# Issuing the transposes of the second layer norm one token tile later, behind the next tile's output projection

### Which function is being tuned?

```python
x = x + attention(layernorm(x))          # ends with  out @ Wo, Wo 2048 x 2048
...
def _layernorm(x, axis=-1, eps=1e-5):
    m = jnp.mean(x, axis=axis, keepdims=True)
    v = jnp.var(x, axis=axis, keepdims=True)
    return (x - m) / jnp.sqrt(v + eps)
...
mixed = jnp.einsum('btd,rde->bte', x, factors)   # factors 8 x 2048 x 2048
mixed = mixed / math.sqrt(rank) + bias
...
x = x + ffn(layernorm(x))
```

### What was edited?

The transposes, copies and store of a tile move into a function emit_trW. It is called for tile t-1 behind the 64 matmuls of tile t and ahead of that tile's residual add and statistics; the last tile is done behind the loop. What is computed, and with how many instructions, stays as it was. The waits stay too, but point to the tile of the function's argument. The matmuls of tile t+1 still wait for the copies of tile t-1 (evict_at), whose half of PSUM they use.

```diff
+        ln2_at = {}
+
+        def emit_trW(tt):
+            bi = tt % 2
+            ps = psA if tt % 2 == 0 else psB
+            for g in range(4):
+                gs = 512 * (g % 2)
+                tw = [(c_ln2, ln2_at[tt])]
+                if g < 2:
+                    tw.append((c_r1, r1_at[tt]))
+                else:
+                    tw.append((c_trF_ev, c_trF_ev.n - 1))
+                for j in range(4):
+                    blk = g * 4 + j
+                    E("tensor", ... e.matmul(
+                        out=ps[:, gs + j * 128:gs + (j + 1) * 128],
+                        lhsT=ln2w[bi][:, blk * 128:(blk + 1) * 128], rhs=ident[:],
...
+                E("scalar", ... e.activation(
+                    out=ln2ts[bi][:, g * 512:(g + 1) * 512], in_=ps[:, gs:gs + 512],
+                    func=AF.Copy),
+                  waits=evw, inc=c_trF_ev)
+            trFw_at[tt] = c_trF.n
+            evict_at[tt] = c_trF_ev.n
+            E("scalar", ... e.dma_start(
+                out=ln2t_s[tt], in_=ln2ts[bi][:]),
...
         for tt in range(NT):
...
                     first = False
+            if tt >= 1:
+                emit_trW(tt - 1)
             E("vector", lambda e, bi=bi, ps=ps: e.tensor_add(
                 out=r1_sb[bi][:], in0=ps[:, :], in1=x_re[bi][:]),
...
               inc=c_ln2)
-            for g in range(4):
...
-            l2w_at[tt] = c_l2w[bi].n
+            ln2_at[tt] = c_ln2.n
+        emit_trW(NT - 1)
```

More of the change, by code:

```diff
@@ L1020, in _emit_seq @@
         evict_at = {}
+        ln2_at = {}
[11 more added lines that the diff above has]
+                    blk = g * 4 + j
+                    E("tensor", lambda e, blk=blk, gs=gs, j=j, bi=bi, ps=ps: e.matmul(
+                        out=ps[:, gs + j * 128:gs + (j + 1) * 128],
+                        lhsT=ln2w[bi][:, blk * 128:(blk + 1) * 128], rhs=ident[:],
+                        start=(j == 0), stop=(j == 3)),
+                      waits=(tw if j == 0 else []),
+                      inc=(c_trF if j == 3 else None))
+                evw = [(c_trF, c_trF.n)]
+                if g == 0 and tt >= 2:
+                    evw.append((c_l2w[bi], l2w_at[tt - 2]))
+                E("scalar", lambda e, g=g, gs=gs, bi=bi, ps=ps: e.activation(
+                    out=ln2ts[bi][:, g * 512:(g + 1) * 512], in_=ps[:, gs:gs + 512],
[3 more added lines that the diff above has]
+            evict_at[tt] = c_trF_ev.n
+            E("scalar", lambda e, tt=tt, bi=bi: e.dma_start(
+                out=ln2t_s[tt], in_=ln2ts[bi][:]),
+              waits=[(c_trF_ev, c_trF_ev.n)], inc=c_l2w[bi], inc_amt=16)
+            l2w_at[tt] = c_l2w[bi].n
         for tt in range(NT):
```

### What does the profiler show before the change?

The page is one execution under the profiler, slowest core; times in us unless marked ns, Lnnn a source line. Parts: engine busy times, 40 slices in busy tenths (PEclk is TensorE's granted clock), DMA queues, the critical chain, the costliest instruction groups (busy, mean ns, idle before and its releaser), DMA issues.

```text
span 7357.7 us, 67817 instructions; the slowest of 8 cores (7307.3 to 7357.7 us)
## 1 busy us (share of the span) xinstructions
PE 4321.1 (59%) x23712; PEld 1936.2 (26%) x23712; DVE 1229.5 (17%) x2164; ACT 1665.4 (23%) x3289; POOL 209.6 (3%) x300
## 2 busy tenths in 40 slices
PE   3664666565656636656646636666666666365566
PEld 1321222222222212222213313222222323122222
DVE  1221311111112110000012213212212112000000
ACT  2231222222222213320013221232232232133000
POOL 0000000000000000000000000000000000000000
PEclk8776766676776766877767668767766777687777
DMA  4002176767630042232241021000000000522322
GB/s 85 32 29 25 43 139 134 143 132 140 135 74 21 18 106 86 86 118 85 84 109 35 29 21 43 19 17 24 19 17 24 19 17 15 134 86 86 122 85 85
DMA packets 299615, 500.59 MB, mean 68 GB/s; under 512 B 141345, under 2 KB 227617, under 8 KB 262433
## 3 DMA queue, kind: packets, MB, share of 16 engines
q0 software_dynamic: 88704, 199.77, 14.8%
q1 hardware_dynamic: 188066, 220.44, 9.4%
q10 hardware_dynamic: 22528, 76.04, 2.6%
HBM read 418.59 MB, written 117.44 MB: 73 GB/s over the span
## 4 chain that ended last, share of the span: by engine, by line
PE 54%; ACT 14%; DMA 11%; DVE 9%; issue 7%; another core or an unknown queue 2%; ACTq 1%; SPq 1%; POOL 0%; DVEq 0%; POOLq 0%
PE psA L905 6%; PE psA L637 6%; PE psA L379 6%; PE psA L1174 3%; PE psB L1174 3%; PE psA L1037 3%; PE psB L1037 3%; DMA stage_w_u<-wkvb 3%; DMA ln2T_u<-ln2t_s 3%; PE psB L868 3%; PE psB L873 3%; ACT ptpool L885 3%; PE psA L505 2%; PE psB L379 2%
## 5 line engine op out<-in xcount | busy, mean ns | idle before, releaser
L885 ACT ACTIVATE ptpool<-psB 128x512 bf16<-128x512 f32 (+3 forms) x1280 | 632.4, 531 | 755.9 <-PE psB L873 746.5
L868 PE MATMUL psB<-QnT_u,KnT_u 128*128 128x512 bf16 (+3 forms) x1280 | 514.6, 412 | 305.0 <-ACT ptpool L885 304.9
L905 PE MATMUL psA<-ptpool,Vh_u 128*128 128x512 bf16 (+3 forms) x1280 | 457.7, 406 | 279.8 <-DVE ptpool L892 222.7
L873 PE MATMUL psB<-QpeTa_u,kpeT_aug 66*128 66x512 bf16 (+3 forms) x1280 | 536.7, 419 | 111.0 <-DMA QpeTa_u<-sb_st 111.0
L637 PE MATMUL psA<-qa_nT,wqbnh_u 128*128 128x512 bf16 x1536 | 416.3, 441 | 187.7 <-DVE otst_u L964 150.0
L379 PE MATMUL psA<-wa_bf,ln1T_u 128*128 128x512 bf16 x1536 | 489.4, 434 | 58.6 <-DVE ln1T_u L352 47.5
L892 DVE TENSOR_TENSOR ptpool<-ptpool,maskT 128x128 bf16<-128x128 bf16 x512 | 115.4, 225 | 1740.8 <-ACT ptpool L885 1740.8
L1037 PE MATMUL psA<-wo_bf_u,OT_wo_u 128*128 128x512 bf16 x1024 | 257.9, 419 | 174.6 <-DMA wo_bf_u<-wo 174.6
L905 PEld LDWEIGHTS psA<-ptpool,Vh_u 128*128 128x128 bf16 x1280 | 131.8, 103 | 683.1 <-issue 666.6
L637 PEld LDWEIGHTS psA<-qa_nT,wqbnh_u 128*128 128x128 bf16 x1536 | 166.5, 110 | 448.9 <-issue 334.5
L505 PE MATMUL psA<-wqbpe_bf,qa_nT 128*128 128x512 bf16 x768 | 169.7, 385 | 163.5 <-ACT wqbpe_bf L489 163.5
(11 more groups left out here) (152 smaller groups left out, 4699.8 us busy)
## 6 DMA issues: line engine op xcount, KB each, us to landing
acc_f<-fac POOLq DMA_DIRECT2D x128, 1024.0 KB, 8.4
xs_u<-x SPq DMA_DIRECT2D x32, 1024.0 KB, 5.2
xre_u<-x SPq DMA_DIRECT2D x32, 1024.0 KB, 4.9
r_s<-r1sb_u ACTq DMA_DIRECT2D x32, 1024.0 KB, 3.9
r1f_u<-r_s SPq DMA_DIRECT2D x32, 1024.0 KB, 6.8
out<-outsb_u SPq DMA_DIRECT2D x32, 1024.0 KB, 4.7
stage_w_u<-wqb SPq DMA_DIRECT2D x32, 768.0 KB, 5.0
stage_w_u<-wkvb SPq DMA_DIRECT2D x64, 256.0 KB, 3.1
```

What stands on the lines that cost most here:

```text
L868: E("tensor", lambda e, hb=hb, kt=kt, q0=q0, wd=wd, boff=boff: e.matmul(out=psB[:, boff:boff + wd], lhsT=KnT[hb][:, kt * 128:(kt + 1) * 12 ...
L873: E("tensor", lambda e, hb=hb, kt=kt, q0=q0, wd=wd, boff=boff: e.matmul(out=psB[:, boff:boff + wd], lhsT=kpeT_aug[:, kt * 128:(kt + 1) * 128],
L885: E("scalar", lambda e, q0=q0, wd=wd, boff=boff, pto=pto: e.activation(out=ptpool[:, pto + q0:pto + q0 + wd], in_=psB[:, boff:boff + wd], ...
L905: E("tensor", lambda e, hb=hb, kt=kt, q0=q0, wd=wd, pto=pto: e.matmul(out=psA[:, q0:q0 + wd], lhsT=Vh[hb][:, kt * 128:(kt + 1) * 128], rhs ...
```

### How fast was the old version?

| | before |
|---|---|
| time, median of 2 runs | 7452.62 us (7409.93 to 7495.31) |
| time of the profiled execution | 7359.25 us |
| span of its slowest core (core 3) | 7357.7 us |
| spans of the 8 cores | 7307.3 to 7357.7 us |
| TensorE matmul busy | 4321.1 us (59%) |
| ScalarE busy | 1665.4 us (23%) |
| VectorE busy | 1229.5 us (17%) |
| mean granted TensorE clock, 8 cores | 0.716 to 0.721 |
| chain that ended last, TensorE's share | 54% |
| the same, ScalarE, DMA and VectorE | 14%, 11% and 9% |

### Faster or slower?

The edit saved 5.4% of the run time.

| | before | after |
|---|---|---|
| median of all executions | 7396.34 us (10, 7308.14 to 7495.31) | 7062.78 us (12, 6937.27 to 7193.46) |
| ratio after to before, 95% interval | | 0.9458 [0.9376, 0.9539] |
| time of the profiled execution | 7359.25 us | 6960.18 us |
| spans of the 8 cores | 7307.3 to 7357.7 us | 6907.3 to 6958.6 us |
| mean granted TensorE clock, 8 cores | 0.716 to 0.721 | 0.732 to 0.741 |

The change made the kernel 5.4% faster. The medians of all executions also hold those in which one die ran at a lower clock; the ratio is taken from the undisturbed ones, of which those after the change took 6937.27 to 6960.18 us.

What follows compares the result with a forecast made beforehand. The prediction put TensorE's 11.47 us idle wait for residual add and layer norm on the chain in all 32 tiles. From 7415 us it took 345 - 40 + 20 = 325 us off, giving 7090 us, range 7010 to 7165 us.

Steps and rivals of the forecast that it cites:

- it would be done before the 15 us of matmuls over it are: Output projection: the layer norm, run under about 15 us of the next tile's matmuls, should finish before they do.
- the store of the residual sum: Output projection: issued some 8 us after the add begins, it should land within a new tile's 18 to 19 us.
- 30 of 32 waits go, 345 us: Output projection: TensorE's layer norm waits vanish except in each sequence's last tile, 30 x 11.5 = 345 us less.
- a little comes back, since matmuls that follow an idle wait start slowly: 20 us: Output projection: 64 matmuls take 13.8 us without a slow start, against 14.63 us measured; 0.7 us for 30 tiles.
- About 1.3 us a tile with the handover, 40 us in all: Output projection: next matmuls wait for the last two copies from the PSUM half just used by transposes, 40 us added.
- starting point: Whole kernel before the change: taken near 7415 us, between the profiled execution at 7359 us and the median of 7453 us.
- The way to no gain: Output projection: TensorE without pauses granted only 1.2 GHz, 64 matmuls 13.8 us longer, the time ending near 7,530 us.

### Why was the prediction right in its direction and short in its size?

**The main cause** is that TensorE no longer waits for the layer norm of a tile before it may begin the next tile's matmuls. The wait for the normalised tile was 367.9 us in 32 tiles and is 20.1 us in 2, 348 us less. With that wait alone put back into the changed kernel, all else as changed, the ratio to the kernel before went from 0.9458 to 0.9916 [0.9871, 0.9962]. What then stays, some 62 us, is that the transposes run inside the wait instead of behind it: 322.4 us of wait, and 45.47 instead of 66.78 us of transposes. The order of instructions on ScalarE and VectorE is the same before and after; only TensorE's order changed.

**The layer norm is hidden in every tile but the last of a sequence.** The prediction said that it would be done before the 15 us of matmuls over it are; it is, with 4.9 us to spare in a tile of the profiled execution. Two more passes of 2.1 us per tile cost the kernel before 134 us of wait and the changed one 12 to 16 us, by core. The prediction also expected the store of the residual sum, which the next add waits for, to land in time. It is issued at 2889.65 us in a tile whose next add starts at 2897.49 us, and such stores land after 3.9 us, so this did not bind either.

**"30 of 32 waits go, 345 us"** held: they were 348 us.

**The step that failed is "a little comes back, since matmuls that follow an idle wait start slowly: 20 us".** The mechanism was right, its size was not: the gap cost some 52 us. The 64 matmuls of a tile took 502.25 us in all before and take 458.15 us now, the transposes 66.78 and 45.45 us: 65 us less, of which 13 us are not the gap's, as told below. The prediction left the transposes out, although they stood directly behind the gap: 8 of them took 1.01 us there and take 0.61 us now. And it took 14.63 us for a tile of 64 matmuls from a single row, one of the fastest, where the mean before was 502.25 / 32 = 15.7 us; it is 458.15 / 32 = 14.3 us now. That most of this comes from the idle gap was shown by filling the gap with 44 matmuls of no use while the wait stayed: ratio 0.9913 [0.9868, 0.9959], with the matmuls at 470.58 us and the transposes at 48.43 us.

As rows show it: in the kernel before, TensorE did nothing for 11.5 us in each tile, and the granted clock was 0.50 at the end of that gap (3219 to 3224 us), in the transposes (3224.0 to 3226.5 us) and in the first matmuls of a tile (3198 to 3199 us). Behind them it was 1.00 (3200 to 3212 us). The mean over the first of the two stages with the output projection was 0.76 and is 0.97 now. A granted clock of 0.50 is the 1.2 GHz level. A matmul of 512 columns takes 13.97 / 64 = 0.218 us now, which is the 2.4 GHz level. The Trainium skill, "TensorE: Matmul & The Clock Gate", in Part 1 on the clock gate, says that TensorE is at 1.2 GHz when it has been idle and at 2.4 GHz when it has been busy. The trace agrees, with 1.01 us behind the gap against 0.61 us behind matmuls for the same 8 transposes.

Not all of the 65 us is that. In the profiled execution before, five tiles of that stage ran at a granted clock of 0.81, between the two levels, behind their start at half clock. Their 64 matmuls took 17.47 to 18.56 us each, 13 us more in all than five average tiles of the ten others behind a gap. What brings the 0.81 on stays open: it came up without the gap too, in the changed kernel with two more passes. So 31 us of the matmuls and 21 us of the transposes are left for the gap, some 52 us in place of 20.

**"About 1.3 us a tile with the handover, 40 us in all"** was nearly right. The waits for ScalarE's copies were 14.7 us before and are 20.8 + 23.5 = 44.3 us now, 30 us more. In a tile in the middle of the stage these are two waits, of 0.67 and 0.84 us.

**The sum:** - 348 - 65 + 30 = -383 us, and the two stages with the output projection, one per sequence, became 382 us shorter in the profiled executions. The prediction had - 345 - 20 + 40 = -325 us. The other difference is its starting point, which has to do with the level and not with the change: it took 7415 us, between a profiled execution at 7359 us and a median of 7453 us. From its 7090 us to the 6960 us of the profiled execution after the change are 130 us: 58 us of the sum, 56 us of the starting point and 16 us of stages that the change does not touch. So the time fell below the range of 7010 to 7165 us. That the median of all executions, 7062.78 us, lies in it is luck: the sum behind it was short.

**The way to no gain did not occur.** The prediction feared that a TensorE without pauses would be granted only 1.2 GHz. It was granted a higher clock, not a lower one: 0.97 and 0.96 in the two stages.

### What carries over to other kernels?

When an in-order engine waits in every tile for a chain on other engines, and the next tile's work needs nothing of that chain, issue the dependent part one tile later; the change is worth the wait of one tile times the number of tiles less one per stage, minus the new handover of the buffers, as long as the chain is shorter than the work put over it. Then add what the gap costs in TensorE's clock: compare the mean of the same instructions behind a gap and far from one, over all tiles and for everything that stands behind the gap, not from one row. Look at the granted clock of each stretch as well, so that tiles slowed by something else are not counted to the gap.

### What was not expected of the hardware?

TensorE did more work in less time: 1320 useless matmuls, 289.80 us of busy time in the profile of that kernel, made the kernel about 64 us faster (30 to 97 us by the interval). They kept the clock up in a gap that was there anyway: the mean granted clock of its first stage was 0.97, against 0.76 in the kernel before.

All eight cores together ran the dense stage near full clock: from 2770 to 2960 us, inside the first of the two stages on every core after the change, the granted clock is 0.98 or 0.99 on each. It was not without falls: on core 5 two tiles of that stage fell to half clock at their start with no gap of 11 us ahead of them, and their 64 matmuls took 15.66 us instead of 13.97 us. The first two of the eight rows:

```profile
2770.00:2960.00 190.00, 172.25 (x890) 80.86 (x888) 25.21 (x11) 106.38 (x155) 0.00 (x0) 0.98 0.44 155
...
2770.00:2960.00 190.00, 172.24 (x890) 80.89 (x889) 25.21 (x11) 109.42 (x157) 0.00 (x0) 0.98 0.45 156
```

The Trainium skill, "TensorE: Matmul & The Clock Gate", Part 1, tells of a peak-current limit that takes a die to 13/16 of the clock (0.81) once three of its cores run dense matmuls, and advises to budget that for all cores. Here the measurement differs for this execution. But that level was seen too: in the kernel before, from 2906 to 2921 us, as told above, and in the changed kernel with two more layer norm passes. There core 2 showed, in two stretches inside the matmuls of the first stage (columns as for the stages above),

```profile
2810.00:2823.00 13.00, 13.00 (x62) 5.91 (x61) 0.00 (x0) 11.23 (x14) 0.00 (x0) 1.00 0.40 158
2845.50:2861.00 15.50, 15.50 (x60) 6.42 (x59) 0.00 (x0) 11.35 (x14) 0.00 (x0) 0.81 0.50 169
```

with 64 matmuls in 16.96 us at 0.81 and in 13.97 us at 1.00. What decides between 0.81 and 1.00 was not tried.

The stores of the transposed tile took longer to land, 6.6 us at the median in the first stage against 2.7 us, while 140 instead of 82 GB/s were moved; no wait for them shows among those of TensorE.
